# Attention-mixing block with eight routed experts on one core: the seam between its two stages, and where its empty tiles stand

## The chip, the cores and the metric

One core of a Trainium2 chip. The metric is device time in microseconds (us), the median of three runs.

## What is computed

The input is 4096 tokens of width 256 (four sequences of 1024). Two branches read the same normalized input and are added to it:

```python
xn = _layernorm(x, axis=-1)
x = x + _L0_attn_ref(xn, ...) + _L0_ffn_ref(xn, gate_w, w1, w2, w3)
```

The first branch is a token-mixing block: a layer norm, products for key, value and receptance, an output product, a second layer norm, a product to 1024 keys with silu, a product back to 256, and a gate. The second is a mixture of eight experts of inner width 512, each token going to two of them:

```python
for e in range(NUM_EXPERTS):
    w_e = jnp.sum(multiplier * (top2_idx == e), axis=-1)
    h = jax.nn.silu(x @ w1[e].T) * (x @ w3[e].T)
    out = out + w_e[:, None] * (h @ w2[e].T)
```

## The kernel before

The program has two stages on the same five engines, with hand-written orders for each.

**The mixing stage** works on eight blocks (`NB`) of 512 tokens. A loop over periods `p` runs several blocks at once, shifted: block `p + 1` in its first products, block `p` in the second norm, block `p - 1` in the key and value products (`keys`, `values`, L1458 and L1547), and block `p - 2` in its last step, where DVE makes `uu` (`gated`, L1185), TensorE turns it (`gated_turn`, L1526), DVE adds it to the result `xx` (`finished`, L1191) and SyncE stores it (L380). Beside this, period `p` prepares the weights of expert `e = p - 1`: a load to `stage`, squares, a scale, and two f16 halves, `ehi` from ACT (L736) and `elo` from DVE (L1218), which SyncE stores to a scratch in device memory (L402, L404). The period after the last block, `p = 9`, holds on TensorE the turn of block 7 alone.

**The expert stage** works on 71 tiles (`NT`) of 128 slots. Slots are sorted by expert and each expert's are filled up to whole tiles. 71 tiles is the most that any routing can need; with this input's routing, 66 tiles hold rows and five hold none. The place of a slot comes from the bases `pbx` that DVE works out in `route_bases`. An empty slot reads token row 0 and adds zeros to one of 128 spare rows behind the output. For each tile:

- GpSimd gathers 128 rows to `xg` (L535), ten tiles ahead.
- ACT and DVE split them into two f16 halves `xs` (`x_act` L730, `x_dve` L1250), and SyncE turns them by DMA to `xt` (`turn_slots`, L415). This is four tiles ahead (`XR`, `LEAD`).
- TensorE multiplies by the expert's first two matrices (`up`, 12 matmuls, L1688). ACT makes `sa` (L873), DVE `hh` (L1395), ACT and DVE the halves `hs` (L880, L1401), SyncE turns them to `htr` (`turn_hidden`, L420).
- TensorE multiplies by the third matrix (`down`, 12 matmuls, L1699). ACT scales to `yb` (L886), and GpSimd adds the rows to the output in device memory (`add_slots`, L550).

TensorE runs four `up` products, then `down(i)` and `up(i + 4)` in turn. Ahead of each it reads the tile's place in the weight table to a register (`value_load`, shown as TENSOR_LOAD at L1669), and in the first twelve tiles also the number of experts that must be loaded (L1673, `tile_need`).

All eight experts' halves have a place in the tensor `ew`, most of which lies over buffers of the mixing stage; `home(e)` gives it. SyncE loads experts 0 to 5 in period 8 (`load_expert`, L370) and experts 6 and 7 at the end. SyncE issues its DMAs in program order. In period 8 and after: the store of block 6, twelve loads, the two stores of expert 7's halves, four turns to `xt`, four loads, the store of block 7, then `turn_hidden` and `turn_slots` by turns.

**Adds in order.** Two adds to the same rows may not be in flight together. Add `i` waits until add `i - 2` has landed. It also waits for add `i - 1` where tile `i` is another expert's first, and, before, where it is one of the empty tiles:

```python
if i >= 3:
    so_far = pool.value_load(add_need[0:1, i:i + 1], min_val=16, max_val=16 * (NT // 2 + 2))
    pool.wait_ge(e_add[(i - 1) % 2].sem, so_far)
```

The table `add_need` is made in `route_experts` from `far`, which is 1 for such tiles. The program ends when the last two adds have landed.

Of the kernel before, what the change touches and what calls it, by code (L numbers as in the profile page):

```python
# [5 lines left out]
ALU = mybir.AluOpType  # L6
ACT = mybir.ActivationFunctionType
AX = mybir.AxisListType
F32 = mybir.dt.float32
# [48 lines left out]
def build(nc, x, vecs, gate, wmix, wexp, out):  # L58
    ctx = ExitStack()
    with ctx:  # L60
# [15 lines left out]
        def tensor(name, shape, dt):  # L76
            return sb(name, shape, dt)[0]

        def tensor_at(name, shape, dt, start):

            return sb(name, shape, dt, start)[0]

        def here():

            place[0] = (place[0] + 31) // 32 * 32
            return place[0]
# [10 lines left out]
        halfneg = tensor("halfneg", [P, NJ], F32)  # L97
        spare = tensor("spare", [P, 1], F32)
        tiny = tensor("tiny", [P, 3], F32)
        to50 = tensor("to50", [P, 3], F32)  # L100
# [59 lines left out]
        squares = tensor_at("squares", [P, 3, 4, H], BF16, stage_b_at)  # L160
        ehi = tensor("ehi", [P, 3, EW // 3], F16)
        elo = tensor("elo", [P, 3, EW // 3], F16)
        stage_b = tensor_at("stage_b", [P, EW], F32, stage_b_at)
# [34 lines left out]

        ew = tensor_at("ew", [P, E * 2 * EW], F16, early)
        place[0] = late  # L200
# [30 lines left out]
        def D(name, credit=0):  # L231
            return Signal(name, credit, 16)

        def need(eng, signal, n):

            if n > 0:
                eng.wait_ge(*signal.at(n))
# [38 lines left out]

        e_w = [D(f"e_w{e}") for e in range(E)]
        e_here = Signal("e_here")
# [30 lines left out]
        def there(b):  # L309

            return 0 <= b < NB

        def alone(eng):

            eng.sem_inc(passed.sem, 1)

        def home(e):

            return (e + 2) % E * 2 * EW

# [7 lines left out]
        def _(sp):  # L328
# [39 lines left out]
            def load_expert(e):  # L368
                for a in (0, EW):
                    sp.dma_start(ew[:, home(e) + a:home(e) + a + EW],  # L370
                                 ew_d[e * P:(e + 1) * P, a:a + EW]).then_inc(*e_w[e].one)

            def mix_io(p):
                u = p % 2
                if p == 0:
                    sp.wait_ge(*wst_lo.at(1))
                    sp.dma_start(stage_flat, wexp[0:P, :]).then_inc(*w_ld.one)
                if there(p - 2):
                    sp.wait_ge(*m_x2.at(p - 1))
                    sp.dma_start(block_rows(out, p - 2), xx[u][:]).then_inc(*m_st[u].one)  # L380
                    if there(p):
                        sp.wait_ge(*m_st[u].at(p // 2))
                        sp.dma_start(xx[u][:], block_rows(x, p)).then_inc(*m_ldx[u].one)
                if p == NB:

                    sp.wait_ge(*w_st.at(2 * (E - 1)))
                    sp.wait_ge(*m_wo.at(NB))
                    sp.wait_ge(*m_low[CMK].at(NB))
                    sp.wait_ge(*m_acc.at(NB))
                    for e in range(EARLY):  # L390
                        if e == EARLY - 1:
                            sp.wait_ge(*r_slots.at(1))
                        load_expert(e)
                if there(p + 2) and p >= 0:
                    sp.wait_ge(*m_hn[1].at(p + 1))
                    sp.wait_ge(*m_acc.at(p + 1))
                    sp.wait_ge(*a_st[STORE[p + 2]].at(STORED[p + 2]))
                    sp.dma_start(xn[u][:], block_rows(xn_d, p + 2)).then_inc(*m_ldn[u].one)
                if there(p - 1):
                    e = p - 1  # L400
                    sp.wait_ge(*w_lo.at(3 * (e + 1)))
                    sp.dma_start(ew_d[e * P:(e + 1) * P, 0:EW],  # L402
                                 ehi[:, :, :].rearrange("p a b -> p (a b)")).then_inc(*w_st.one)
                    sp.dma_start(ew_d[e * P:(e + 1) * P, EW:2 * EW],  # L404
                                 elo[:, :, :].rearrange("p a b -> p (a b)")).then_inc(*w_st.one)
                    if e + 1 < E:
                        sp.dma_start(stage_flat, wexp[(e + 1) * P:(e + 2) * P, :]).then_inc(*w_ld.one)
            for p in range(-1, NB + 1):
                mix_io(p)

            def turn_slots(i):

                sp.wait_ge(*e_xlo.at(i + 1))
                need(sp, e_up, i - XR + 1)
                sp.dma_start_transpose(out=xt[i % XR][:], in_=xs[i % XR][:]).then_inc(*e_xt[i % XR].one)  # L415

# [4 lines left out]

            for i in range(XR):
                turn_slots(i)
            sp.wait_ge(*w_st.at(2 * E))
            for e in range(EARLY, E):
                load_expert(e)
# [8 lines left out]
        def _(pool):  # L435
# [121 lines left out]
            for e in range(E):  # L557
                pool.wait_ge(*e_w[e].at(2))
                pool.sem_inc(e_here.sem, 1)
# [12 lines left out]
        def _(act):  # L572
# [239 lines left out]
            for p in range(2, NB + 2):  # L812
# [36 lines left out]
                if there(e):  # L849
                    expert_high(e, 1)  # L850
                    expert_high(e, 2)
                if p == NB:
                    for i in range(XR):
                        x_act(i)
# [48 lines left out]
        def _(dve):  # L903
# [3 lines left out]
            def done(ins):  # L907

                steps[0] += 1
                ins.then_inc(*r_dve.one)  # L910
                dve.wait_ge(*r_dve.at(steps[0]))
# [94 lines left out]
            def route_bases():  # L1006
# [12 lines left out]
                done(dve.tensor_tensor_scan(pinc[:], ones[:, 0:E], padf[:], 0.0, ALU.mult, ALU.add))  # L1019
                done(dve.tensor_tensor(pbx[:], pinc[:], padf[:], ALU.subtract))  # L1020
                done(dve.tensor_tensor(dlt[:], pbx[:], first_of, ALU.subtract))
                done(dve.tensor_tensor(em(pos), em(pos), dlt[:, :].unsqueeze(2).to_broadcast([P, E, NJ]), ALU.add))
# [20 lines left out]
            def route_experts():  # L1043

                done(dve.tensor_scalar(tile_exp[:], tile0[:], pbx[:, 1:2], None, ALU.is_ge))
                for e in range(2, E):
# [8 lines left out]
                done(dve.tensor_scalar(far[:, 1:NT], far[:, 1:NT], 1.0, None, ALU.is_ge))  # L1055
                done(dve.scalar_tensor_tensor(far[:, 1:NT], tile0[:, 1:NT], pinc[:, E - 1:E], far[:, 1:NT],
                                              ALU.is_ge, ALU.max))
                done(dve.scalar_tensor_tensor(add_need[:, 1:NT], far[:, 1:NT], 16.0, pairs[:, 0:NT - 1],
# [263 lines left out]
            for p in range(2, NB + 2):  # L1322
# [50 lines left out]
                if there(e):  # L1373
                    expert_low(e, 1)
                    expert_low(e, 2)
                if p == NB:
                    for i in range(XR):
                        x_dve(i)
# [34 lines left out]
        def _(pe):  # L1413
# [205 lines left out]

            for p in range(2, NB + 2):  # L1620
                n, a, c, f, e = p + 1, p, p - 1, p - 2, p - 1
# [36 lines left out]
                if there(c):  # L1658
# [3 lines left out]
                    values(c, 7)  # L1662

            pe.wait_ge(*r_ready.at(1))
            alone(pe)

            def weights_of(i):

                return pe.value_load(tile_off[0:1, bass.ds(i, 1)], min_val=0, max_val=(E - 1) * 2 * EW)  # L1669

            def needed_by(i):

                return pe.value_load(tile_need[0:1, bass.ds(i, 1)], min_val=1, max_val=E)  # L1673
# [37 lines left out]

            for i in range(LEAD):
                up(i, i, weights_of(i), needed_by(i))
# [38 lines left out]
```

## Time and profile before

| | us |
|---|---|
| median of 3 runs | 728.1 (726.97 to 728.19) |
| the profiled execution, device time | 730.14 |
| its span, first to last instruction | 728.3 |
| TensorE (PE) matmul busy | 668.3 (92%) |
| VectorE (DVE) busy | 432.2 (59%) |
| ScalarE (ACT) busy | 391.5 (54%) |
| GpSimd (POOL) busy | 308.8 (42%) |

Every time in the trace counts from the first instruction. The mixing stage ends near 410 us and the expert stage fills the rest. In a row of the timeline, "[1.37 <-DVE uu L1185]" says that the engine was idle for 1.37 us before the instruction, and what ended that. PEld is TensorE's weight load, PEclk its granted clock (1.00 is 2.4 GHz, 0.50 is 1.2 GHz), SPq the sequencer of SyncE, PEldq that of TensorE. In the chain of waits "issue" is time in which the engine waited for nothing that the profile shows. L numbers are lines of the kernel before.

### The profile page before, as it was taken

How to read it: one execution, taken by the hardware profiler on the slowest of the kernel's cores; microseconds unless marked ns; L12 is line 12 of the kernel's file. 1: busy time of each engine (PE TensorE's matmuls, PEld its weight loads, DVE VectorE, ACT ScalarE, POOL GpSimd, SP SyncE). 2: the span in 40 equal slices, each digit the busy share in tenths (PEclk: the TensorE clock that was granted, in tenths of full speed). 3: DMA queues.
4: the chain of work that ended last, by engine and by line, in shares of the span. 5: the costliest groups of instructions: out<-in, count | busy, mean ns of one | idle time of the engine just before them, and what ended most of it. 6: DMA issues, size and time to landing. Idle time of an engine off the chain costs nothing.

```text
span 728.3 us, 11555 instructions
## 1 busy us (share of the span) xinstructions
PE 668.3 (92%) x3274; PEld 423.8 (58%) x3275; DVE 432.2 (59%) x761; ACT 391.5 (54%) x617; POOL 308.8 (42%) x293
## 2 busy tenths in 40 slices
PE   2899999999999999999999688999999999999980
PEld 2465676667777676775666244555655655565550
DVE  6799698786978778677485143444444444444420
ACT  3556765876747577574645044454545445454530
POOL 6342000000017878670500015566666676666532
PEclk9999999999999999999999899999999999999995
DMA  8633114123051520604349999899999999999952
GB/s 315 226 117 123 52 34 173 58 109 152 1 230 30 201 62 2 241 21 178 116 184 399 350 219 136 147 175 157 174 146 181 156 172 168 159 173 152 160 89 26
DMA packets 156442, 108.51 MB, mean 149 GB/s; under 512 B 119568, under 2 KB 148496, under 8 KB 155120
## 3 DMA queue, kind: packets, MB, share of 16 engines
q1 hardware_dynamic: 140432, 89.17, 45.6%
q0 software_dynamic: 15680, 18.69, 18.0%
q8 instruction: 19, 0.31, 0.2%
q14 instruction: 23, 0.19, 0.1%
q10 hardware_dynamic: 288, 0.15, 0.1%
HBM read 49.51 MB, written 30.55 MB: 110 GB/s over the span
## 4 chain that ended last, share of the span: by engine, by line
PE 81%; DMA 7%; ACT 4%; DVE 3%; issue 3%; POOL 1%; POOLq 0%; ACTq 0%; DVEq 0%
PE ps L1458 23%; PE ps L1688 23%; PE ps L1547 13%; PE ps L1699 12%; DMA out<-yb,slot_to 4%; PE ps L1506 4%; PE ps L1420 2%; PE ps L1436 2%; DMA xt<-xs 2%; PE ps L1557 1%; DMA htr<-hs 1%; PE ps L1526 1%; ACT ht L646 1%; DMA x<-x_in 0%; DVE flo L1088 0%
## 5 line engine op out<-in xcount | busy, mean ns | idle before, releaser
L1688 PE MATMUL ps<-ew,xt 128*128 x852 | 197.9, 384 | 4.5 <-DMA xt<-xs 4.5
L550 POOL DMA_INDIRECT out<-yb,slot_to x71 | 112.7, 1588 | 125.3 <-DMA out<-yb,slot_to 72.7
L1688 PEld LDWEIGHTS ps<-ew,xt 128*128 128x128 f16 x852 | 83.9, 99 | 92.9 <-issue 8.4
L1395 DVE SCALAR_TENSOR_TENSOR hh<-ps,gsc,sa 128x512 f32<-128x512 f32 x71 | 53.3, 751 | 139.2 <-ACT sa L873 130.1
L1699 PE MATMUL ps<-ew,htr 128*128 x852 | 105.8, 274 | 11.5 <-issue 6.6
L1547 PE MATMUL ps<-sk,wval 128*128 128x512 f32 x256 | 114.9, 593 | 0.0
L873 ACT ACTIVATE sa<-ps,unx 128x512 f32<-128x512 f32 x71 | 48.8, 687 | 122.7 <-PE ps L1688 122.7
L1699 PEld LDWEIGHTS ps<-ew,htr 128*128 128x128 f16 x852 | 79.9, 98 | 44.1 <-issue 29.1
L535 POOL DMA_INDIRECT xg<-xn_scratch,slot_from x71 | 74.2, 1045 | 61.6 <-DVE xs L1250 50.4
L505 POOL DMA_INDIRECT slot_scratch<-pay,slot x64 | 78.3, 1224 | 23.7 <-issue 19.5
L1547 PEld LDWEIGHTS ps<-sk,wval 128*128 128x128 f32 x256 | 47.8, 190 | 49.0 <-issue 46.1
L489 POOL TENSOR_SCALAR rstd<-mv 128x4 f32<-128x4 f32 x8 | 2.0, 251 | 168.7 <-DVE mv L1171 168.7
L1458 PE MATMUL ps<-chi,whi 128*128 128x512 f32 x160 | 69.8, 436 | 1.5 <-ACT tc L705 1.0
L1401 DVE TENSOR_TENSOR hs<-hh,hs 128x512 f16<-128x512 f32 x71 | 49.3, 695 | 29.3 <-ACT hs L880 29.1
L880 ACT ACTIVATE hs<-hh 128x512 f16<-128x512 f32 x71 | 44.7, 629 | 39.1 <-DVE hh L1395 35.8
L1458 PE MATMUL ps<-chi,wlo 128*128 128x512 f32 x160 | 63.2, 395 | 0.0
L1458 PE MATMUL ps<-clo,whi 128*128 128x512 f32 x160 | 63.2, 395 | 0.0
L714 ACT ACTIVATE sk<-ps 128x512 f32<-128x512 f32 x64 | 37.3, 599 | 30.0 <-PE ps L1458 30.0
L1458 PE MATMUL ps<-fhi,whi 128*128 128x512 f32 x96 | 40.5, 421 | 3.7 <-DVE flo L1088 3.6
L1458 PE MATMUL ps<-flo,whi 128*128 128x512 f32 x96 | 38.3, 399 | 0.0
L1458 PE MATMUL ps<-fhi,wlo 128*128 128x512 f32 x96 | 38.2, 398 | 0.0
L1458 PEld LDWEIGHTS ps<-chi,whi 128*128 128x128 f32 x160 | 30.2, 188 | 11.8 <-issue 3.9
(184 smaller groups left out, 961.6 us busy)
## 6 DMA issues: line engine op xcount, KB each, us to landing
stage<-wexp_in SPq DMA_DIRECT2D x8, 1536.0 KB, 9.8
ew<-ew_scratch SPq DMA_DIRECT2D x16, 768.0 KB, 10.7
ew_scratch<-ehi SPq DMA_DIRECT2D x8, 768.0 KB, 6.2
ew_scratch<-elo SPq DMA_DIRECT2D x8, 768.0 KB, 7.5
x<-x_in SPq DMA_DIRECT2D x8, 512.0 KB, 6.4
xx<-x_in SPq DMA_DIRECT2D x8, 512.0 KB, 4.0
out<-xx SPq DMA_DIRECT2D x8, 512.0 KB, 3.0
xn_scratch<-xq SPq DMA_DIRECT2D x6, 512.0 KB, 3.1
```

Of the source, the lines that this page charges most:

```text
L505: pool.indirect_dma_start(out=slot_d, out_offset=rows_of(slot, i), in_=pay[:, 2 * i:2 * i + 2], in_offset=None).then_inc(*r_sc.one)
L535: pool.indirect_dma_start(out=xg[i % GR][:], out_offset=None, in_=xn_d, in_offset=rows_of(slot_from, i)).then_inc(*e_g[i % GR].one)
L550: pool.indirect_dma_start(out=out, out_offset=rows_of(slot_to, i), in_=yb[i % YR][:], in_offset=None, compute_op=ALU.add).then_inc(*e_add[ ...
L714: act.activation(sk[n % SK][:], ps[:, 6 + q % 2, :], ACT.Silu).then_inc(*m_sk.one)
L873: act.activation(sa[i % 2][:], ps[:, UP[i % 2][0], :], ACT.Silu, scale=unx[:, i:i + 1]).then_inc(*e_sa.one)
L880: act.activation(hs[i % 2][:, 0:F], hh[i % 2][:], ACT.Copy).then_inc(*e_hhi.one)
L1395: dve.scalar_tensor_tensor(hh[i % 2][:], ps[:, UP[i % 2][1], :], gsc[:, i:i + 1], sa[i % 2][:], ALU.mult, ALU.mult).then_inc(*e_h.one)
L1401: dve.tensor_tensor(hs[i % 2][:, F:2 * F], hh[i % 2][:], hs[i % 2][:, 0:F], ALU.subtract).then_inc(*e_hlo.one)
L1458: last = pe.matmul(ps[:, bank, :], ww[:, a:a + P], t[:, c, :], start=(c == 0 and i == 0), stop=(c == HC - 1 and i == 2))
L1547: last = pe.matmul(ps[:, m, :], wval[:, a:a + P], sk[(KQ * c + q) % SK][:], start=(q == 0), stop=(q == KQ - 1))
L1688: last = pe.matmul(ps[:, bank, :], xt[v % XR][:, t, :], ew[:, bass.ds(off + (part + w + c * F), F)], start=(c == 0 and n == 0), stop=(c == ...
L1699: last = pe.matmul(ps[:, DOWN[v % 4], 0:H], htr[v % HR][:, t, :], ew[:, bass.ds(off + (part + W2 + k * H), H)], start=(k == 0 and n == 0), ...
```

## The change

Four edits, which leave the arithmetic of every token as it is.

- **First inputs.** `x_act` and `x_dve` of tiles 0 to 3 move from period 8 to period 7 on ACT and DVE, and their four turns on SyncE move ahead of the store of block 6 and of all weight loads.
- **Last expert.** Expert 7's halves are made where `ew` has their place (the same bytes as before) and are neither stored nor loaded again. `e_w` has seven members, and GpSimd takes expert 7 as present when the twenty-fourth `elo` part is made. Expert 6 is loaded behind experts 0 to 5.
- **First product.** TensorE's period 9 is gone from the loop. It runs `up` of tile 0, then the turn of block 7, then `up` of tiles 1 to 3.
- **Empty tiles.** `room`, the number of slots in tiles without rows, is added to each base, so that tiles 0 to 4 are the empty ones and expert 7 ends at tile 70. `far` now marks tiles 1 to 5 in place of 66 to 70.

```diff
+                if p == NB:
+                    for i in range(XR):
+                        turn_slots(i)
...
-                if there(p - 1):
+                if 0 <= p - 1 < E - 1:
...
-            sp.wait_ge(*w_st.at(2 * E))
-            for e in range(EARLY, E):
+            sp.wait_ge(*w_lo.at(3 * E))
+            for e in range(EARLY, E - 1):
                 load_expert(e)
...
-                pool.wait_ge(*e_w[e].at(2))
+                pool.wait_ge(*(e_w[e].at(2) if e < E - 1 else w_lo.at(3 * E)))
...
-                if p == NB:
+                if p == NB - 1:
                     for i in range(XR):
                         x_act(i)
...
+                done(dve.tensor_scalar(room[:], pinc[:, E - 1:E], -1.0, float(P * NT), ALU.mult, ALU.add))
+                done(dve.tensor_scalar(pbx[:], pbx[:], room[:], None, ALU.add))
...
-                done(dve.scalar_tensor_tensor(far[:, 1:NT], tile0[:, 1:NT], pinc[:, E - 1:E], far[:, 1:NT],
-                                              ALU.is_ge, ALU.max))
+                done(dve.scalar_tensor_tensor(far[:, 1:NT], tile0[:, 1:NT], room[:], far[:, 1:NT],
+                                              ALU.is_le, ALU.max))
...
-                if p == NB:
+                if p == NB - 1:
                     for i in range(XR):
                         x_dve(i)
...
-            for p in range(2, NB + 2):
+            for p in range(2, NB + 1):
...
-            for i in range(LEAD):
+            pe.wait_ge(*r_ready.at(1))
+            alone(pe)
+            up(0, 0, weights_of(0), needed_by(0))
+            gated_turn(NB - 1)
+            for i in range(1, LEAD):
                 up(i, i, weights_of(i), needed_by(i))
```

SyncE from the store of block 6 on, before (`xx` is the result of a block, `xt` the turned inputs of a tile, `htr` its turned hidden values):

```order
L380 DMA out<-xx_117 128x4x256
L370 DMA ew<-ew_scratch 128x3072 x12
L402 DMA ew_scratch<-ehi 128x3072
L404 DMA ew_scratch<-elo 128x3072
L415 DMA_TRANSPOSE xt_182<-xs_178 128x4x128
L415 DMA_TRANSPOSE xt_183<-xs_179 128x4x128
L415 DMA_TRANSPOSE xt_184<-xs_180 128x4x128
L415 DMA_TRANSPOSE xt_185<-xs_181 128x4x128
L370 DMA ew<-ew_scratch 128x3072 x4
L380 DMA out<-xx_118 128x4x256
L420 DMA_TRANSPOSE htr_196<-hs_194 128x8x128
```

and with the change:

```order
L379 DMA_TRANSPOSE xt_181<-xs_177 128x4x128
L379 DMA_TRANSPOSE xt_182<-xs_178 128x4x128
L379 DMA_TRANSPOSE xt_183<-xs_179 128x4x128
L379 DMA_TRANSPOSE xt_184<-xs_180 128x4x128
L391 DMA out<-xx_118 128x4x256
L372 DMA ew<-ew_scratch 128x3072 x14
L391 DMA out<-xx_119 128x4x256
L424 DMA_TRANSPOSE htr_195<-hs_193 128x8x128
```

The four turns stand first, two stores and two loads are gone, and nothing but the last block's store is between the loads and the first turn of hidden values.

TensorE where the mixing stage ends, before (`sk` and `wval` are the last value products, `uu` the turn of block 7):

```order
L1547 MATMUL ps<-sk_132,wval 128x512 x2
L1526 MATMUL ps<-id_49,uu 128x128 x8
L1669 TENSOR_LOAD tile_off
L1669 ISA x2
L1673 TENSOR_LOAD tile_need
L1673 ISA x2
L1688 ISA
L1688 MATMUL ps<-ew,xt_182 128x512
```

and with the change:

```order
L1551 MATMUL ps<-sk_133,wval 128x512 x2
L1670 TENSOR_LOAD tile_off
L1670 ISA x2
L1674 TENSOR_LOAD tile_need
L1674 ISA x2
L1689 ISA
L1689 MATMUL ps<-ew,xt_181 128x512
...
L1689 MATMUL ps<-ew,xt_181 128x512 x3
L1530 MATMUL ps<-id_49,uu 128x128 x8
L1670 TENSOR_LOAD tile_off
```

The turn of block 7 now stands behind the twelve matmuls of tile 0, and the register reads of tile 1 behind the turn.

DVE in period 7, with the change (`xs` are the inputs' second halves, `clo` the second halves for the gate and key products of block 7, `uu` the last step of block 6):

```order
L1222 SCALAR_TENSOR_TENSOR ew<-stage,scl,ew 128x1024 x3
L1254 SCALAR_TENSOR_TENSOR xs_177<-xg_107,xs_177 128x256
L1254 SCALAR_TENSOR_TENSOR xs_178<-xg_108,xs_178 128x256
L1254 SCALAR_TENSOR_TENSOR xs_179<-xg_109,xs_179 128x256
L1254 SCALAR_TENSOR_TENSOR xs_180<-xg_110,xs_180 128x256
L1092 TENSOR_TENSOR clo_123<-mixf_vc,chi_121 128x1024
L1086 SCALAR_TENSOR_TENSOR mixf_vc<-dif,vec,h2t_146 128x512 x2
L1182 TENSOR_TENSOR xx_119<-xx_119,xn_141 128x1024
L1092 TENSOR_TENSOR clo_122<-mixf_vc,chi_120 128x1024
L1189 SCALAR_TENSOR_TENSOR uu<-tc,ps 128x1024
```

The four `xs` rows are the ones that moved in; before, `clo` followed the expert's parts directly.

## Rows read from the trace of the kernel before

**Rows 1.** The page, busy time by engine.

```profile
PE 668.3 (92%) x3274; PEld 423.8 (58%) x3275; DVE 432.2 (59%) x761; ACT 391.5 (54%) x617; POOL 308.8 (42%) x293
```

**Rows 2.** Chain of waits, 399 to 438: start us, us, what.

```profile
399.80 12.95 DMA xt<-xs
...
412.94 5.31 PE ps L1688 x12
...
421.22 6.74 DMA htr<-hs
...
428.10 1.50 PE ps L1699 x12
429.60 2.59 PE ps L1688 x12
...
437.07 1.37 issue
```

**Rows 3.** Timeline of PE, 396 to 430: start us, us, line, operation.

```profile
397.24 8.74 PE L1547 MATMUL ps<-sk,wval 128*128 128x512 f32 x20
407.35 1.09 PE L1526 MATMUL ps<-id,uu 128*128 128x128 f32 x8 [1.37 <-DVE uu L1185]
412.94 13.40 PE L1688 MATMUL ps<-ew,xt 128*128 x48 [4.49 <-DMA xt<-xs]
```

**Rows 4.** Timeline of SyncE (DMA issues), 381 to 415.

```profile
381.49 6.93 SPq L370 DMA_DIRECT2D ew<-ew_scratch  x12
...
399.80 13.08 SPq L415 DMA_TRANSPOSE xt<-xs  x4
412.93 2.28 SPq L370 DMA_DIRECT2D ew<-ew_scratch  x4
```

**Rows 5.** Windows around PE's idle time.

```profile
405.00:412.00 7.00, 2.07 (x11) 1.01 (x9) 2.45 (x2) 0.00 (x0) 0.00 (x0) 1.00 1.05 383
411.90:418.80 6.90, 5.86 (x14) 2.18 (x15) 0.00 (x0) 0.47 (x1) 0.00 (x0) 0.51 0.95 272
```

**Rows 6.** Register reads of PE's sequencer, 400 to 412 and 429 to 444 (ns).

```profile
L1669 PEldq TENSOR_LOAD <-tile_off x1: 1103/1103/1103, 407.5 to 407.5; - x1
...
L1673 PEldq TENSOR_LOAD <-tile_need x1: 1237/1237/1237, 409.0 to 409.0; - x1
...
L1669 PEldq TENSOR_LOAD <-tile_off x6: 300/677/783, 430.1 to 441.6; - x6
```

**Rows 7.** Timelines of DVE and PE, 376 to 407.

```profile
376.30 1.21 DVE L1185 SCALAR_TENSOR_TENSOR uu<-tc,ps 128x1024 f32<-128x1024 f32 x1
...
398.85 1.42 DVE L1250 SCALAR_TENSOR_TENSOR xs<-xg,xs 128x256 f16<-128x256 f32 x4
406.07 1.22 DVE L1185 SCALAR_TENSOR_TENSOR uu<-tc,ps 128x1024 f32<-128x1024 f32 x1 [5.80 <-issue]
...
378.18 1.03 PE L1526 MATMUL ps<-id,uu 128*128 128x128 f32 x8
```

**Rows 8.** Timeline of GpSimd and ACT: output adds at either end.

```profile
431.97 1.63 POOL L550 DMA_INDIRECT out<-yb,slot_to  x1 [29.62 <-ACT yb L886]
...
438.31 1.60 POOL L550 DMA_INDIRECT out<-yb,slot_to  x1 [3.41 <-DMA out<-yb,slot_to]
...
693.18 1.55 POOL L550 DMA_INDIRECT out<-yb,slot_to  x1 [2.39 <-DMA out<-yb,slot_to]
...
695.12 0.46 ACT L886 ACTIVATE yb<-ps,uny 128x256 f32<-128x256 f32 x1
...
697.04 1.55 POOL L550 DMA_INDIRECT out<-yb,slot_to  x1 [2.31 <-DMA out<-yb,slot_to]
...
702.74 1.55 POOL L550 DMA_INDIRECT out<-yb,slot_to  x1 [4.15 <-DMA out<-yb,slot_to]
...
709.53 0.47 ACT L886 ACTIVATE yb<-ps,uny 128x256 f32<-128x256 f32 x1 [4.03 <-PE ps L1699]
...
721.39 1.55 POOL L550 DMA_INDIRECT out<-yb,slot_to  x1 [3.51 <-issue]
```

More of the change, by code:

```diff
@@ L81, in tensor_at, with home @@
             return sb(name, shape, dt, start)[0]
+        def home(e):
+            return (e + 2) % E * 2 * EW
         def here():
@@ L98, in build @@
         spare = tensor("spare", [P, 1], F32)
+        room = tensor("room", [P, 1], F32)
         tiny = tensor("tiny", [P, 3], F32)
@@ L160, in build @@
         squares = tensor_at("squares", [P, 3, 4, H], BF16, stage_b_at)
-        ehi = tensor("ehi", [P, 3, EW // 3], F16)
-        elo = tensor("elo", [P, 3, EW // 3], F16)
+        place[0] += 4 * EW
+        ew = tensor_at("ew", [P, E * 2 * EW], F16, early)
+        ehi, elo = (ew[:, home(E - 1) + a:home(E - 1) + a + EW].rearrange("p (a b) -> p a b", a=3) for a in (0, EW))
+        assert stage_b_at == early + home(E - 1) * 2 and home(E - 2) == 0
         stage_b = tensor_at("stage_b", [P, EW], F32, stage_b_at)
@@ L197, in build @@
         counted = tensor_at("counted", [P, 2, NJ * E], F32, route_at)
-        ew = tensor_at("ew", [P, E * 2 * EW], F16, early)
         place[0] = late
@@ L275, in build @@
         w_hi, w_lo, w_st = Signal("w_hi"), Signal("w_lo"), D("w_st")
-        e_w = [D(f"e_w{e}") for e in range(E)]
+        e_w = [D(f"e_w{e}") for e in range(E - 1)]
         e_here = Signal("e_here")
@@ L315, in alone @@
             eng.sem_inc(passed.sem, 1)
-        def home(e):
-            return (e + 2) % E * 2 * EW
         stage_flat = stage[:, :, :].rearrange("p a b -> p (a b)")
@@ L371, in load_expert, with turn_slots @@
                                  ew_d[e * P:(e + 1) * P, a:a + EW]).then_inc(*e_w[e].one)
+            def turn_slots(i):
+                sp.wait_ge(*e_xlo.at(i + 1))
+                need(sp, e_up, i - XR + 1)
+                sp.dma_start_transpose(out=xt[i % XR][:], in_=xs[i % XR][:]).then_inc(*e_xt[i % XR].one)
             def mix_io(p):
                 u = p % 2
+                if p == NB:
+                    for i in range(XR):
+                        turn_slots(i)
                 if p == 0:
@@ L405, in mix_io @@
                                  elo[:, :, :].rearrange("p a b -> p (a b)")).then_inc(*w_st.one)
-                    if e + 1 < E:
-                        sp.dma_start(stage_flat, wexp[(e + 1) * P:(e + 2) * P, :]).then_inc(*w_ld.one)
+                    sp.dma_start(stage_flat, wexp[(e + 1) * P:(e + 2) * P, :]).then_inc(*w_ld.one)
             for p in range(-1, NB + 1):
                 mix_io(p)
[L411 to L415, printed above, removed]
             def turn_hidden(i):
@@ L420, in turn_hidden @@
                 sp.dma_start_transpose(out=htr[i % HR][:], in_=hs[i % 2][:]).then_inc(*e_ht[i % HR].one)
-            for i in range(XR):
-                turn_slots(i)
-            sp.wait_ge(*w_st.at(2 * E))
-            for e in range(EARLY, E):
+            sp.wait_ge(*w_lo.at(3 * E))
+            for e in range(EARLY, E - 1):
                 load_expert(e)
@@ L1662, in _ @@
                     values(c, 7)
-            pe.wait_ge(*r_ready.at(1))
-            alone(pe)
             def weights_of(i):
```

## The prediction

> **What bounds the kernel now.** I read the page first, then the chain of waits, then the timelines where the chain leaves TensorE. The page shows TensorE busy 92% of the span [rows 1]. So most of the time is TensorE's own work, which this change neither adds to nor takes from. What can go is the time in which the chain runs through something else. It does so in two places.
>
> The first is the seam. The last value products end at 397.24 + 8.74 = 405.98 us. TensorE then turns block 7 at 407.35 and idles 4.49 us until the first `up` at 412.94, ended by the DMA turn of tile 0's inputs [rows 3]. The chain shows that turn lasting 12.95 us from its issue at 399.80 [rows 2]. It is late twice: it is issued only after the inputs' halves are made in period 8, and it stands in SyncE's queue behind twelve weight loads issued from 381.49 on [rows 4], in a stretch where the DMA engines are fully used [rows 5]. The idle time then costs a second time: the granted clock is 1.00 in 405 to 412 and 0.51 in 411.9 to 418.8 [rows 5], that is the lower level of 1.2 GHz, and the first `up` takes 5.31 us where a later one takes 2.59 [rows 2]. Last, the first hidden values' turn takes 6.74 us, behind four more weight loads [rows 2, 4], and the first `down` starts at 428.10.
>
> The second place is the end. The last `yb` is ready at 709.53 + 0.47 = 710.00, but its add is issued at 721.39 [rows 8]. From 702.74 to 721.39 the four steps between five adds take 4.66 us each: these are the five tiles without rows, each waiting for the add before it. Adds of tiles with rows stand 3.86 us apart (693.18 and 697.04) [rows 8], since only every second one must have landed.
>
> **The change, part by part.** I follow TensorE from 405.98 to the first `down`, then ask what of the shift reaches the end.
>
> *Period 7.* Four `x_dve`, 1.42 us [rows 7], move in ahead of `clo`, and DVE is a chain there up to `uu` of block 6, written from 376.30 to 377.51. It becomes ready at 378.93, where TensorE wants it at 378.18 [rows 7]: a stall of 0.75 us. ACT's four halves lie ahead of DVE's and beside the expert's parts that DVE is still making. I take +0.7; the ends are 0 (if some other wait absorbs it) and 2.8 (ACT's and DVE's shares both on the path, each the 1.42). SyncE issues the four turns there. At 399.80 they took 13.08 us, with the queue full [rows 4]; here only one expert's store and load stand ahead. They delay the weight loads by 0 to 13 us, I think 1 to 2. Expert 0's loads are the first two, and between 381.49 and 406.7 lie 25 us, so that costs nothing up to the 13.
>
> *First `up`.* Its inputs are turned and its weights there, so it starts when the value products end, at 405.98 + 0.7 = 406.7, if the sequencer has read its two registers by then. Those reads took 1.10 and 1.24 us in this crowded stretch [rows 6], 2.9 us with the small steps between them. TensorE's sequencer runs ahead of the array: the reads for the next step begin at 430.1 [rows 6], while the `up` from 429.60 still has 2 us to go [rows 2]. The value products are slower matmuls (8.74 us for 20), so the same number in the queue hides more. I cost the reads at nothing here; without that cover they cost up to 2.9. At the full clock the `up` takes 2.59: over at 409.3.
>
> *Turn of block 7.* 1.09 us [rows 3]: over at 410.4. DVE's `finished` and the last store follow, and DVE does them ahead of tile 0's `hh`. That moves `hh` behind 411.6 and the halves `hs` to about 414.
>
> *`up` of tiles 1 to 3.* The reads for tile 1 stand behind the turn, which is short, so part of them shows. The ends are 0 and 2.3; I take 1.0. Then 3 x 2.59 = 7.8 us: over at 419.2.
>
> The Trainium skill ("DMA: Bandwidth & Descriptors", Latency and other measured facts) gives a register load from memory a floor of about 600 ns. The trace doesn't bear it out as a floor (300 at the least, 1237 at the most). By it the reads for tile 1 would fit under the turn, and the result would be 1.0 less.
>
> *First `down`.* It needs `htr` of tile 0. Issued at about 414, with loads and store out of the queue by then (the two loads and two stores that are gone, and expert 6 issued at 399 and not at 412.93), it takes less than the 6.74 of before: about 4, landing at 418. With the whole 6.74 it is 420.7. So `down` starts at 419.2 where it was 428.10: **-8.9 us**. The ends: -10.6 (reads and period 7 free) and -4.7, with reads that show fully (2.9 + 2.3, where I had 1.0).
>
> *From there on* the ramp has the same instructions. It has gaps like the 1.37 at 437.07 [rows 2], in which the sequencer reads three registers at 0.68 us in the middle [rows 6]. I leave it as it is. The rest is TensorE's pace, so the shift reaches the last tiles whole.
>
> *Empty tiles.* They cost TensorE as much at the front as at the end. Now the last adds are of tiles with rows. On the old time scale: `yb` to add takes 697.04 - (695.12 + 0.46) = 1.46 us [rows 8], so the last add can't be issued before 710.00 + 1.46 = 711.5. It also waits for the add two before. Tile 66's would be issued 3.9 after 697.04, at 701.0. Tiles 68 and 70 follow by an add's whole time each, at most the 5.70 from 697.04 to 702.74: 706.7 and 712.4. Tiles 67 and 69 take GpSimd 1.55 us each in between, so I add 0.5 and take 712.9, where it was 721.39: **-8.5 us**, ends -9.9 and -6.5 (each of the two steps 1 us longer in company).
>
> The chained adds at the front are covered: 431.97 to 438.31 is 6.34 us for one [rows 8]. Five of them behind a pace of 3.9 make a lag of 12 us at most, and TensorE notices nothing before eight results are waiting or a gather is four tiles late, 16 us.
>
> *Last expert in place.* No time of its own: what it frees is the queue, counted above. *Two more small DVE operations* in `route_bases`, some 0.4 us in period 3, where TensorE has no idle time to show: nothing; on the path they would cost the 0.4.
>
> **Sum.** -8.9 - 8.5 = -17.4 us. The profiled execution took 730.14 (span 728.3), 2.0 over the median of 728.1; the same sum makes it 712.7 with a span of 710.9. For the median: 728.1 - 17.4 = **710.7 us**.
>
> **The rivals.**
>
> *A late and cold front (14%).* The register reads show fully, TensorE idles near 406, and the first product still runs at 1.2 GHz, 5.31 for 2.59. For it: the 1.10 and 1.24 us reads. Against: the sequencer's lead, and an idle time of 2.9 at most where 4.49 went before the low clock. The front gives 4.7 - 2.7 = 2.0, and the total is 728.1 - 2.0 - 8.5 = 717.6.
>
> *A shorter ramp too (14%).* With the weight loads over 10 us earlier, the reads fall from 0.68 to 0.30 and the gaps after the first steps go, some 4 us in all: 706.7. For it: the slow reads lie behind the loads. Against: the last load was issued by 415.2 [rows 4] and the reads are slow from 430 to 442 still, in traffic that stays. The skill's section named above says that lighter load on device memory makes each DMA's fixed cost smaller; no run here shows it yet.
>
> *The end stays chained (6%).* If adds of tiles with rows can't overlap at all there, five steps of 5.70 from 697.04 end at 725.5, 4.2 later than before: 728.1 - 8.9 + 4.2 = 723.4. Against: the 3.86 between two adds before.
>
> *The front doesn't move (3%).* Something else holds tile 0, such as its hidden turn: only the end's 8.5, 719.6. This is also where the change would land if moving inputs did nothing.
>
> *Slower (3%).* The chain of empty adds at the front becomes the bound. There the DMA engines are full, all 128 rows of each gather are row 0, and every add hits the same spare rows. GpSimd issues gathers behind adds, so a late add makes late inputs. It takes effect past a lag of 16 us, and eats the gain once five steps cost (16 + 17.4) / 5 + 3.9 = 10.6 us each. At 12 us the lag is 40, TensorE loses 24, and the time is 728.1 - 17.4 + 24 = 735. Against: one step took 6.34 at the worst.
>
> **How the numbers follow.** The forecast has 60%. Its own ends are 728.1 - 20.5 = 707.6 and 728.1 - 11.2 = 716.9; the shorter ramp lies below, the late front above. The range of 705.5 to 718 takes these three in and leaves out 12%, and some of their edges. A measurement of this kernel can tell 0.2% (1.5 us) from no change. All cases but the last are faster by more than that: 95%, with 2% for no difference (several costs at once) and 3% for slower.
>
> **What would show it.** In the changed profile: the turns to `xt` issued before 381 and landed long before 400; less than 1.5 us between the last value product and the first `up`; that `up` in 2.6 us, with a granted clock of 1.00 from 400 to 430; the first `down` near 419; no wait of TensorE for `xt`; at the end, adds 3.9 to 5 us apart and the last one within 4 us of its `yb`. The prediction is wrong if the clock falls at the seam, if the first `down` is later than 424, if tiles 5 to 15 wait for inputs, or if the last add is still 8 us behind its `yb`.

## The result, and the profile after

The changed kernel takes **708.56 us** (median of four runs, 707.28 to 711.2) where the kernel before took 727.54 beside it: a ratio of 0.9747, with 0.9726 to 0.9769 as its interval. That is 19 us less; the forecast was 17.4 less, 710.7, inside a range of 705.5 to 718. A second set of runs of the same file, beside the experiments, gave 708.78 and 0.9748 [0.9721, 0.9774]; one run of the kernel before among these, at 880.33 us with a granted clock of 0.75, was disturbed and is left out of the ratio. The profiled execution took 711.20, with a span of 709.4 (730.14 and 728.3 before).

The page of the changed kernel, TensorE's busy time and the chain by engine:

```profile
PE 665.9 (94%) x3274; PEld 422.7 (60%) x3275; DVE 432.6 (61%) x763; ACT 391.5 (55%) x617; POOL 308.8 (44%) x293
...
PE 77%; DVE 7%; DMA 6%; ACT 5%; issue 3%; POOL 1%; POOLq 0%; ACTq 0%; DVEq 0%
```

The work is the same [rows 1]; the 2.4 us less on PE are in the main the first `up` at full speed (2.59 for 5.31). All the rest of the gain is time in which TensorE did not work.

**The seam.** Timeline of PE in the changed kernel (start us, us, operation, idle time before it); it answers to [rows 3]:

```profile
396.80 8.74 PE L1551 MATMUL ps<-sk,wval 128*128 128x512 f32 x20
405.38 2.75 PE L1689 MATMUL ps<-ew,xt 128*128 x12
407.97 1.04 PE L1530 MATMUL ps<-id,uu 128*128 128x128 f32 x8
408.84 7.93 PE L1689 MATMUL ps<-ew,xt 128*128 x36
417.74 1.50 PE L1700 MATMUL ps<-ew,htr 128*128 x12 [0.96 <-issue]
419.08 2.75 PE L1689 MATMUL ps<-ew,xt 128*128 x12
422.43 1.50 PE L1700 MATMUL ps<-ew,htr 128*128 x12 [0.60 <-issue]
```

The first `up` follows the value products with no idle time and takes its 2.6 us. The turn and the other three products follow without a gap. The first `down` starts at 417.74 where it was 428.10 [rows 2]. The windows say that the clock held, where [rows 5] had 0.51 behind the idle time (length, busy time of each engine, granted clock, DMA share, GB/s):

```profile
400.00:430.00 30.00, 27.96 (x137) 14.07 (x136) 12.91 (x20) 10.80 (x21) 5.23 (x4) 1.00 0.99 262
405.00:412.00 7.00, 7.00 (x37) 3.59 (x36) 3.81 (x5) 1.99 (x4) 0.00 (x0) 1.00 1.01 410
```

SyncE's issues in the changed kernel, for [rows 4]:

```profile
372.99 8.41 SPq L379 DMA_TRANSPOSE xt<-xs  x4
381.44 0.58 SPq L391 DMA_DIRECT2D out<-xx  x1
382.61 16.71 SPq L372 DMA_DIRECT2D ew<-ew_scratch  x14
410.30 0.39 SPq L391 DMA_DIRECT2D out<-xx  x1
412.34 1.24 SPq L424 DMA_TRANSPOSE htr<-hs  x1
```

The four turns go ahead of every load, the last two loads (expert 6) are issued at 398.5 and 398.9, 14 us earlier than before, and the hidden turn has less ahead of it. When it lands, ACT shows, whose next `hs` waits for it:

```profile
416.70 0.63 ACT L882 ACTIVATE hs<-hh 128x512 f16<-128x512 f32 x1 [1.48 <-DMA htr<-hs]
```

So it had landed by 416.70, about 4.3 us from its issue, just ahead of the end of the `up` products at 416.78. The first `down` then still waits 0.96 us for TensorE's own sequencer, whose last register read for it is a slow one (ns):

```profile
L1674 PEldq TENSOR_LOAD <-tile_need x1: 727/727/727, 416.5 to 416.5; - x1
```

So about one microsecond hides the turn, and not in every execution: in a kernel below with the same seam ("tiles without rows last") it landed later, and TensorE waited for it:

```profile
417.50 1.50 PE L1698 MATMUL ps<-ew,htr 128*128 x12 [1.09 <-DMA htr<-hs]
```

**The end.** GpSimd's last adds in the changed kernel, with the last `yb` on ACT; they answer to [rows 8]:

```profile
690.63 1.55 POOL L552 DMA_INDIRECT out<-yb,slot_to  x1 [2.35 <-DMA out<-yb,slot_to]
694.53 1.55 POOL L552 DMA_INDIRECT out<-yb,slot_to  x1 [2.35 <-DMA out<-yb,slot_to]
696.39 1.55 POOL L552 DMA_INDIRECT out<-yb,slot_to  x1 [0.30 <-issue]
700.01 1.55 POOL L552 DMA_INDIRECT out<-yb,slot_to  x1 [2.07 <-DMA out<-yb,slot_to]
702.33 1.55 POOL L552 DMA_INDIRECT out<-yb,slot_to  x1 [0.77 <-issue]
...
698.90 0.47 ACT L888 ACTIVATE yb<-ps,uny 128x256 f32<-128x256 f32 x1 [3.92 <-PE ps L1700]
```

The last `yb` is ready at 699.37 and its add is issued at 702.33, 2.96 us behind, where it was 11.39 behind.

**Where the 18.9 us of span went.** First `down`: 428.10 - 417.74 = 10.4. From there to the last `yb`: (710.00 - 699.37) - 10.4 = 0.3. From the last `yb` to its add: 11.39 - 2.96 = 8.4. The tail after that add is 0.2 longer.

Of the 10.4 about 1.0 isn't the change's. PE's value products ahead of the turn of block 6 began at 374.54 before, and at 373.48 after. TensorE's times in the two profiles are 1.0 us apart at 43 us already, before anything was moved, and 0.5 to 1.7 up to 309 us; the four times of the changed kernel alone are spread over 3.9 us. The change's own part at the seam is some 9.4.

### The profile page after: what moved, and what is told of

Read it like the earlier page. It is cut to its first block, busy times and chain, and to the rows that moved or that the text cites. A ratio compares the mean times of both kernels' runs of the same rounds, so it can differ in the third digit from the quotient of the medians.

```text
span 709.4 us, 11553 instructions
## 1 busy us (share of the span) xinstructions
PE 665.9 (94%) x3274; PEld 422.7 (60%) x3275; DVE 432.6 (61%) x763; ACT 391.5 (55%) x617; POOL 308.8 (44%) x293
## 4 chain that ended last, share of the span: by engine, by line
PE 77%; DVE 7%; DMA 6%; ACT 5%; issue 3%; POOL 1%; POOLq 0%; ACTq 0%; DVEq 0%
PE ps L1689 22%; PE ps L1462 21%; PE ps L1551 12%; PE ps L1700 11%; DMA out<-yb,slot_to 5%; PE ps L1510 4%; PE ps L1424 2%; PE ps L1440 2%; PE ps L1561 1%; PE ps L1530 1%; DVE flo L1092 1%; POOL out L552 1%; DVE ew L1222 1%; ACT ht L648 1%; ACT squares L724 1%
## 5 line engine op out<-in xcount | busy, mean ns | idle before, releaser
L1689 PE MATMUL ps<-ew,xt 128*128 x852 | 195.1, 379 | 0.0
L1462 PEld LDWEIGHTS ps<-chi,whi 128*128 128x128 f32 x160 | 30.1, 188 | 10.9 <-issue 2.8
```

The source lines that it names most:

```text
L1462: last = pe.matmul(ps[:, bank, :], ww[:, a:a + P], t[:, c, :], start=(c == 0 and i == 0), stop=(c == HC - 1 and i == 2))
L1689: last = pe.matmul(ps[:, bank, :], xt[v % XR][:, t, :], ew[:, bass.ds(off + (part + w + c * F), F)], start=(c == 0 and n == 0), stop=(c == ...
```

## The experiments

Twelve kernels ran, in three groups; those of one group share a chip and the runs of the kernel before (727.09, 726.64 and 727.47 us). Edits are against the changed kernel unless it is said otherwise.

**The changed kernel again.** Its numbers are above: 708.78, with the first `down` at 417.37 in its profile.

> The changed kernel itself, once more, beside the three others on one chip. Any theory: 0.9747 of the kernel before within 0.3%. It tells how far profiles and times of one kernel scatter, for the small differences below.

### The two halves of the change

**The kernel before, with tiles without rows first.** Lines of `route_bases` and of the adds' needs alone:

```diff
+room = tensor("room", [P, 1], F32)
 ...
+done(dve.tensor_scalar(room[:], pinc[:, E - 1:E], -1.0, float(P * NT), ALU.mult, ALU.add))
+done(dve.tensor_scalar(pbx[:], pbx[:], room[:], None, ALU.add))
 ...
-... tile0[:, 1:NT], pinc[:, E - 1:E], far[:, 1:NT], ALU.is_ge, ALU.max ...
+... tile0[:, 1:NT], room[:], far[:, 1:NT], ALU.is_le, ALU.max ...
```

> The kernel before with the empty tiles put first and nothing else changed. Theory (two gains that add up): the seam stays, with the idle time of 4.5 us and the low clock after it, and the first down product near 428; only the end shortens, the last add is issued about 3 us after its result instead of 11.4. 8.5 us less than before, so about 719. Rival (the gain at the end only exists because the seam moved, or the chained adds at the front cost something): 3 us or less, 724 or more.

Measured: 719.52, ratio 0.9892 [0.987, 0.9915], 7.6 less. The first `down` stayed at 428.03 and the last add went out 2.3 behind its `yb`. The end is worth about 8 by itself, and the front doesn't feel it.

**The changed kernel, with tiles without rows last.** The same lines the other way.

> The changed kernel with the empty tiles back at the end. Theory: the seam is as in the changed kernel (first product within 0.5 us of the last value product, first down product near 418), and the shift goes through to the end whole, since the chain of five empty adds hangs on tile 65: 9.3 to 10 us less than before, about 718 to 719. Rival (the end was bound by adds that don't move with TensorE): 5 us or less, 723 or more. The two single edits together should give the 19 us of the whole change within 1.5 us.

Measured: 716.97, ratio 0.9857 [0.9836, 0.9878], 10.1 less. The first `down` is at 417.50, and the last add (710.54) is 11.5 behind its `yb` again. 7.6 + 10.1 = 17.7, beside 17.9 and 19.0 for both in their two sets of runs: the halves add up.

### Inside the seam

**The turn of block 7 ahead of the first `up`.**

```diff
-up(0, 0, weights_of(0), needed_by(0))
 gated_turn(NB - 1)
-for i in range(1, LEAD):
+for i in range(LEAD):
     up(i, i, weights_of(i), needed_by(i))
```

> The changed kernel with the turn of block 7 back ahead of the first up product. Theory: TensorE waits 1.4 us for DVE's uu, turns, then has to wait for the two register reads behind the turn; first down product 1.5 to 3 us later, granted clock stays 1.00: about 710.5 to 711.5. Rival A (the clock needs the unbroken row of products): the clock falls to 0.5 for some us and it is 4 us or more slower. Rival B (the block's end on DVE is what sets the first down product, so moving the turn first helps as much as it costs): within 0.7 us of the changed kernel.

Measured: 711.75, ratio 0.9794 [0.9772, 0.9816], some 3 us worse than the changed kernel. PE's timeline:

```profile
406.16 1.09 PE L1530 MATMUL ps<-id,uu 128*128 128x128 f32 x8 [1.38 <-DVE uu L1189]
407.95 10.74 PE L1689 MATMUL ps<-ew,xt 128*128 x48 [0.69 <-issue]
420.01 1.50 PE L1700 MATMUL ps<-ew,htr 128*128 x12 [1.33 <-issue]
```

TensorE waits 1.38 us for DVE's `uu`, then 0.69 more for its own sequencer, and the clock stays at 1.00. An `up` with its data there is what covers that wait.

**The inputs made and turned as late as before**, with the rest of the change kept (`x_act`, `x_dve` back in period NB, the four `turn_slots` back behind the twelve loads):

```diff
-if p == NB - 1:
+if p == NB:
     for i in range(XR):
         x_act(i)        # and x_dve(i)
 ...
-if p == NB:
-    for i in range(XR):
-        turn_slots(i)
 ...
+for i in range(XR):
+    turn_slots(i)
 sp.wait_ge(*w_lo.at(3 * E))
```

> The changed kernel with the first inputs back in period 8: made late, and turned behind the twelve weight loads. Theory: the first up product waits for its turned inputs until the loads are through, near 411.5, idle 5 us or more, the granted clock falls to 0.5 for 6.8 us, the first down product is near 424 to 426: 6 to 8 us more than the changed kernel, 715 to 717. Rival (as the run with the last expert stored showed, what follows the loads in the queue sets the first down product, and the inputs are hidden): 3 us or less.

**The inputs made early, but turned behind the loads** (the edits to SyncE alone):

> The changed kernel with the halves of the first inputs made early, but turned behind the weight loads. Theory (place in the queue alone decides): as with the inputs late, within 1.5 us of that run. Rival (the late halves were what mattered): within 1.5 us of the changed kernel.

Measured: 714.59 (ratio 0.9816 [0.9773, 0.9859]) and 713.38 (0.9798 [0.9754, 0.9843]), 4 to 6 us worse than the changed kernel: the first just below the 715 to 717 that were expected, the second within 1.5 of it, as expected if the place in the queue decides. The chain of the second:

```profile
388.89 19.66 DMA ew<-ew_scratch
408.55 0.03 issue
408.58 0.03 POOLq L560
408.60 0.67 issue
409.27 4.45 PE ps L1688 x12
```

The chain names a count on GpSimd's queue that the last of twelve loads set off. The tiles view has the nearer event: the turn of tile 0's inputs, issued at 389.38, took 19.7 us to land, at 409.08, 0.19 before the `up`. With the inputs late it was issued at 398.08 and landed at 409.03. **Issued 8.7 us apart, the two landed together**, half a microsecond after the last load ahead of them. When the inputs are ready doesn't matter then; their place in SyncE's queue does. In both the `up` ran cold: 4.45 us after 3.1 us of idle time with the inputs early, 5.11 after 4.5 with the inputs late.

**The last expert stored and loaded like the others**, with SyncE's wait for its stores, as before the change (`e_w` and GpSimd's wait follow, not shown):

```diff
-if 0 <= p - 1 < E - 1:
+if there(p - 1):
     ...
-sp.wait_ge(*w_lo.at(3 * E))
-for e in range(EARLY, E - 1):
+sp.wait_ge(*w_st.at(2 * E))
+for e in range(EARLY, E):
     load_expert(e)
```

> The changed kernel with expert 7's halves stored and loaded again as before. Theory: its two stores and two loads (3 MB, 7.5 us at the loads' pace) stand in SyncE's queue ahead of the last block's store and of the first turn of hidden values, so that this lands near 421 to 423 and not at 416.6; the first down product is 4 to 6 us later, and the total 3 to 6 us more than the changed kernel. Rival (the transfers overlap with the turns and nothing is noticed): within 1 us.

Measured: 720.38, ratio 0.9918 [0.989, 0.9946], **11.6 us worse** than the changed kernel beside it, where 3 to 6 were expected. The chain:

```profile
398.44 15.51 DMA ew_scratch<-ew
413.95 0.02 issue
413.97 0.32 SPq L372
...
416.71 10.28 DMA htr<-hs
426.99 0.14 issue
427.13 2.74 PE ps L1701 x12
```

The first `up` runs at 404.94, as in the changed kernel, and all `up` products are done at 417.0. But SyncE stands 15.5 us behind a store; the four loads go out at 413.97, the hidden turn at 416.71 behind them, and it lands 10.28 us later. TensorE idles 10.1 us, and the clock falls to 0.50 (window 420.6 to 430.9). The gain at the seam is gone, with the first `up` still early.

**The last expert's halves stored, but never read.** Two more stores in SyncE's queue, and nobody waits for them:

```diff
-if 0 <= p - 1 < E - 1:
+if there(p - 1):
     ...
-sp.dma_start(stage_flat, wexp[...]).then_inc(*w_ld.one)
+if e + 1 < E:
+    sp.dma_start(stage_flat, wexp[...]).then_inc(*w_ld.one)
```

> The changed kernel, expert 7 kept in place, but its halves also stored to the scratch, which nobody reads; SyncE doesn't wait for them. Theory: storing and loading cost 11.6 us mainly since SyncE waited until 414 for the stores to land and then put four loads ahead of the first turn of hidden values; two bare stores are 1.5 MB more in the queue, which ends near 416 to 418 and not at 414.3: 1 to 3 us more than the changed kernel. Rival (any transfer there pushes the first down product by its own length and the clock falls with it): 5 us or more.

Measured: 713.44, ratio 0.9804 [0.9761, 0.9846], 4 to 5 us worse, where 1 to 3 were expected. The chain:

```profile
410.13 2.77 PE ps L1690 x12
...
413.35 8.80 DMA htr<-hs
422.15 0.14 issue
422.29 1.61 PE ps L1701 x12
```

**The inputs in the slack of period 8**: `x_act` behind `gates(c)` and `x_dve` behind `finished(f)`, both in period NB, so that `uu` isn't held up.

> The changed kernel with the four halves made at the start of period 8, where ACT and DVE are idle, and not in period 7, where they delay uu by 0.6 us on TensorE's path. The turns then start near 382 and the weight loads near 388. Theory: TensorE gets back the 0.6 us of period 7, the loads end 4 us later, which delays the first turn of hidden values: within 1 us of the changed kernel or up to 2 us slower. Rival (loads are never waited for): 0.6 us faster.

Measured: 712.66, ratio 0.9793 [0.975, 0.9835], 3 to 4 us worse, where at most 2 were expected, and a gain was hoped for. The first `up` is 0.4 us earlier (405.14), which was the hope. But the turns go out at 380.42 and not 372.99, the first loads 4 us later, and the queue drains 4 us later. The chain:

```profile
408.61 2.60 PE ps L1689 x12
411.21 0.02 issue
411.23 0.70 ACT sa L875
411.93 0.01 issue
411.94 8.58 DMA htr<-hs
420.52 0.14 issue
420.66 2.06 PE ps L1700 x12
```

**What these have in common.** For eight turns that something waited for: its issue, the landing of the last load or store ahead of it in SyncE's queue, and its own landing (issue plus the time to landing of the tiles view; in the changed kernel the bound by ACT's wait).

| kernel and turn | issued | the one ahead landed | landed | time |
|---|---|---|---|---|
| before, `xt` of tile 0 | 399.80 | 412.28 | 412.74 | 12.9 |
| inputs late, `xt` | 398.08 | 408.48 | 409.03 | 10.9 |
| inputs early, turned late, `xt` | 389.38 | 408.55 | 409.08 | 19.7 |
| before, first `htr` | 421.22 | 426.99 | 427.96 | 6.7 |
| changed, first `htr` | 412.34 | 415.64 | by 416.70 | 4.3 |
| slack of period 8, first `htr` | 411.94 | 419.58 | 420.52 | 8.6 |
| useless stores, first `htr` | 413.35 | 421.17 | 422.15 | 8.8 |
| last expert stored, first `htr` | 416.71 | 426.04 | 426.99 | 10.3 |

The time from issue runs from 4.3 to 19.7 us and says nothing. The time from the landing of what is ahead is 0.5 us for `xt` and 0.9 to 1.1 for `htr`, where the one ahead is block 7's store, itself behind the loads. In these rows a turn lands when what was queued before it has landed. Two more first turns of hidden values fit: 0.9 us behind with the tiles without rows last (417.36), 1.4 with the turn of block 7 ahead of the first `up` (417.86). There is a floor under it: with little ahead, as in the second profile of the changed kernel, the second hidden turn took 3.3 us, so of the 4.3 of the changed kernel's first only about 1 is the queue. The Trainium skill has the rule from the other side ("DMA: Bandwidth & Descriptors", Queues, rings and completion order): each DMA engine takes the descriptors of a ring in order, though a later one may finish before an earlier one. The eight rows agree with the order; none shows an overtaking. Neither a turn issued from another queue nor one ahead of block 7's store was tried. But the kernel before has two gathers of GpSimd, on a queue of their own, issued at 399.54 and 401.40, on either side of the turn of 399.80 (issues between 398 and 402: how many, median us to landing):

```profile
xg<-xn_scratch,slot_from POOLq DMA_INDIRECT x2, 6.2
xt<-xs SPq DMA_TRANSPOSE x2, 12.5
```

Issued later than the turn, the second gather landed some 5 us ahead of it. So full DMA engines alone need not hold a transfer for 13 us, and the greater part of the turn's wait is likely its place in SyncE's queue. How much of it stays open, since a gather isn't a turn.

### The tiles without rows

**No reads of the third register.** TensorE waits once for all eight experts before its first steps, so that a step reads two registers and not three:

```diff
-tiles(pe, lambda i, v, left: step_pe(i, v, left, True), rounds=(0, 1), rest=False)
 pe.wait_ge(*e_here.at(E))
+tiles(pe, step_pe, rounds=(0, 1), rest=False)
```

> The changed kernel, in which TensorE waits once for all eight experts before its first eight steps and so reads two registers in each of them and not three. Theory: the gaps of 0.3 to 1.0 us ahead of the down products of tiles 0 to 8 (4.9 us in sum) are the sequencer's register reads; without the third, two thirds or more of them go: 3 to 4.5 us less than the changed kernel, about 704.5 to 705.5; the wait itself costs nothing, as the last load lands at 414.3 and the first down product starts at 417.7. Rival (the gaps are the memory's slowness and the hidden values' turns are just behind): under 1 us.

Measured: 708.17, ratio 0.9742 [0.9725, 0.9759], where 3 to 4.5 us less than the changed kernel were expected: not told apart from it in the timed runs (its profiled execution took 705.38, below the others' 707.83 to 708.39). The gaps of 0.3 to 1 us ahead of the first `down` products go, and the steps take 3.9 to 4.2 us instead of 4.2 to 4.9. Then the adds of the empty tiles are in the way. GpSimd:

```profile
420.66 1.63 POOL L552 DMA_INDIRECT out<-yb,slot_to  x1 [45.44 <-ACT yb L888]
...
427.40 1.81 POOL L552 DMA_INDIRECT out<-yb,slot_to  x1 [3.81 <-ACT yb L888]
...
432.65 1.58 POOL L552 DMA_INDIRECT out<-yb,slot_to  x1 [2.14 <-DMA out<-yb,slot_to]
...
437.74 1.59 POOL L552 DMA_INDIRECT out<-yb,slot_to  x1 [2.09 <-DMA out<-yb,slot_to]
...
443.26 1.59 POOL L552 DMA_INDIRECT out<-yb,slot_to  x1 [2.61 <-DMA out<-yb,slot_to]
```

They stand 5 to 6.7 us apart and fall up to 8.3 us behind their `yb`. The gathers behind them come late: ACT waits 6.60 us for one, until 456.42 (issued at 449.62, it took 6.8 us itself), the work of ACT and DVE behind it slips, and TensorE idles 0.88 us until DVE's `hh` lets the `up` of 459.22 go. In the changed kernel the adds are 4.4 to 5.4 apart and at most 2.7 behind.

**The tiles without rows between experts 3 and 4**, and that with the edit above as well (`MID` is 4):

```diff
-done(dve.tensor_scalar(pbx[:], pbx[:], room[:], None, ALU.add))
+done(dve.tensor_scalar(pbx[:, MID:E], pbx[:, MID:E], room[:], None, ALU.add))
```

> The changed kernel with its five empty tiles between experts 3 and 4 and not at the front. Theory: at the front their adds, each waiting for the last, go at 4.4 to 5 us a tile while GpSimd should also fetch the next inputs; TensorE's own gaps there hide that in the changed kernel. In the middle the chain runs behind by 5 us at most and is made good. So no gain by itself: within 1.5 us of the changed kernel, with adds 3 and 4 no longer late. Rival (the chain at the front costs the changed kernel something already): 2 us or more faster.

> Empty tiles in the middle and one wait for all experts in place of the third register read. Theory (the run without reads of need didn't gain in the timed runs because the chain of empty adds at the front became the next limit, adds up to 8.3 us behind their results and inputs late): now both are gone and it is 2 to 4 us faster than the changed kernel, 704.5 to 706.5. Rival (the register reads are long only in profiled executions, so that taking them away gains nothing in timed ones): within 1 us of the changed kernel in the timed runs, however short its profile.

Measured: 710.25 (0.9769 [0.974, 0.9797]) and 707.5 (0.9723 [0.9693, 0.9753]), beside 708.78 for the changed kernel. All intervals overlap: inconclusive. In the first the chain in the middle fell up to 8.2 us behind, where 5 at most was expected. The second is the lowest median of all, 1.3 us below the changed kernel, where 2 to 4 were expected, and 1.3 isn't resolved here. In its profile the first adds stand 5 to 7 us apart (421.34, 428.28, 433.18) with rows in their tiles too. That says nothing on the spare rows: the program makes adds 1 and 2 wait for the one before them in every kernel (`if i in (1, 2)`), and the next two stand 3.2 and 3.6 apart. The profile also shows the edge named above: `down` at 417.47 with 0.38 us of idle time that the hidden turn ended.

## Why the prediction was right, point by point

The total was right to 2.1 us, and both terms to 1.5. One step was taken too lightly, the last expert's, and two places were right in size by luck: the reads at the seam, and the steps between the last adds.

- **Period 7, +0.7.** Right: PE's turn waited 0.61 for `uu`, where the forecast had 0.75. The value products ended at 405.54, which with the 1.0 of the program's start is 406.5 on the old scale; the forecast had 406.7.
- **Late twice.** Half right: turned behind the loads, early and late inputs landed within 0.1 us of each other, so only the place in the queue made tile 0 late. What the earlier halves buy is that the turns can stand ahead of the loads.
- **First `up`, no reads shown.** Right, and with room. Its two reads (0.51 and 0.32 us) began at 398.2, 7.3 us ahead of the `up`, beneath the value products, as the forecast had argued; nothing of them shows. Even the 2.9 us of before [rows 6] would have been hidden. The `up` took 2.59 at the full clock.
- **Reads for tile 1, +1.0.** Mis-sized: they took 0.30 us each and showed as nothing. In their place stands 0.96 us ahead of the first `down`, where three reads of 0.55, 0.30 and 0.73 us stand behind the fourth `up`. The forecast had none there; before, the sequencer had done its reads in the time that TensorE spent waiting. The two errors cancel, which is luck, and `down` came at 418.7 on the old scale, where 419.2 was forecast.
- **The hidden turn lands at about 418.** The time was near (416.6 on the changed profile, 417.6 on the old scale), and its reason half right. The forecast gave it 4 us because "loads and store" would be "out of the queue by then". They were not: the store landed 3.3 us after the turn's issue, 1.1 at most before the turn.
- **Last expert in place, "no time of its own".** This is the step that was wrong as a reading, though it left the sum alone. Undone, it costs 11.6 us; its two stores, with no one waiting for them, cost 4 to 5. It is the condition of the seam's gain: it lets the queue drain by 415.6, and past the one microsecond of room, every microsecond later than that moves the first `down` by one (3.9, 5.5 and 10.4 later gave 2.9, 4.6 and 9.4), and with these idle times (4.3, 4.0 and 10.1) came the low clock. The parts of the seam (11.6, 4 to 6 for the inputs, 3 for the first `up`) sum to twice the gain of 10: the first two, each taken away alone, bring back an idle time and the low clock behind it; the third brings back an idle time alone.
- **The end, -8.5.** Right in size: -8.4. The adds of tiles 66, 68 and 70 were forecast at 701.0, 706.7 and 712.9 on the old scale. With 10.6 taken off that is 690.4, 696.1 and 702.3; measured were 690.63, 696.39 and 702.33. The two steps came out by another path, though. The forecast let each wait an add's whole time of 5.70 for the landing of the one two before; the idle times ahead of the adds of 696.39 and 702.33 are 0.30 and 0.77 us of "issue", behind the issues of the adds of tiles 67 and 69, and an add landed in 3.8 to 3.9 us. That the sums agree is in part luck.
- **The ramp left as it is.** Right in size (-0.3). The shorter ramp didn't come, although the reads did shorten (median 0.306 at 412 to 443): gaps of 0.1 to 1.0 stay ahead of the first nine `down` products. They go when the third read goes, and the adds then take the gain.
- **The rivals.** Late and cold: no, unless a part is undone; the two kernels with turns behind the loads have a late and cold front too, at 713 to 715, but by the turns and not by the register reads of that rival. Slower by the chain of empty adds: no, but its mechanism is real. With a faster ramp the lag grew to 8.3 us, half of the 16 that the forecast took as the limit, and TensorE already idled 0.88 us; 16 was too high, at least with a gather that takes 6.8 us itself.

## What to carry to other kernels

Of a transfer that something waits for, don't read how long it takes but what is ahead of it in its queue and when that lands; moving or removing other transfers there is then a change to the critical path, even if nobody waits for them. At such a seam a wait can be paid twice, once as idle time and once as the slow clock behind it (4.45 to 5.31 us for an `up` of 2.59). The gain hangs on several conditions at once: without one of them 3 us of 10 were lost here, or 4 to 6, or all. Costs found by undoing parts one at a time don't add up when several parts hold the same wait away.

## What was unexpected in the hardware

Register reads of 0.30 us came in a stretch with a DMA share of 1.01 and 410 GB/s, where before they took 1.10 and 1.24 us at a share of 1.05 and 383 GB/s [rows 5, 6]. Load on the DMA engines alone doesn't explain the slow ones, and no run here does. The row of the changed kernel (sequencer's reads of `tile_off`, 404 to 411, in ns: least, median, most):

```profile
L1670 PEldq TENSOR_LOAD <-tile_off x2: 301/304/308, 406.9 to 409.4; - x2
```

The issue of a turn on SyncE is not free where the queue is full: 1.2 us alone, 4.75 to 5.62 in the three kernels whose queue drained late, and the four turns of the inputs took 8.41 in the changed kernel though only two stores and one load stood ahead. And the clock went down after idle times of 3.1 to 4.5 us ahead of an `up`, and of 4.0, 4.3 and 10.1 ahead of the first `down` (granted clock 0.50 to 0.72 in the windows behind them), but not after 1.4 and 1.8 (1.00).
